# Two transformer layers on 8 cores: new orders of the pieces on four engines

## The edit

The four strings are replaced by others. No piece is added or taken away, and no other line changes. The first lines of each string, before (-) and after (+), with the whole of TensorE's and the end of VectorE's:

```diff
 TENSOR_ORDER = (
-    "foldw*2 xT0 roped*2 foldw roped*2 foldw scores values foldo roped scores foldo roped*2 foldo*2 xT0 scores "
-    "turnp roped turnp scores roped turnp scores roped turnp*2 roped outs turnp roped scores values turnp*2 roped "
-    "turnp scores*2 turnp roped outs roped turnp*2 roped turnp scores*2 turnp roped outs roped turnp*2 roped "
-    "turnp scores*2 roped turnp outs turnp*2 project0 scores*2 turnp*2 project0 turnp*2 outs scores*2 turnp*2 "
-    "outs turnp*3 outs turn2 turnp*2 up0 turnp up0 logits0 outs down0 up0*2 project0*2 down0 up0*2 cw0 down0 up0 "
-    "bias0 turn2 down0 up0 down0 logits0 down0 up0*2 down0*2 up0*2 down0 up0 down0*2 up0 down0 up0*2 down0*2 "
-    "up0*2 down0*2 up0*2 cw0 down0*3 up0 bias0 turn3 up0*2 qkv1*2 down0*2 up0*2 fill1 down0 fill1 up0 fill1*2 "
-    "down0*2 max1*2 up0*2 max1*2 up0 max1 down0 max1*2 again1 down0 max1*2 up0 max1 down0 up0*2 max1 down0*3 "
-    "max1*2 down0*2 exp1*2 max1 again1 exp1 max1 exp1 again1 max1 exp1*4 turn3 exp1*2 again1 qkv1*2 out1*2 exp1 "
-    "fill1 exp1 fill1*2 exp1*2 out1 exp1*2 fill1 max1*2 out1 max1*2 token1 max1*2 again1 max1 attn1 exp1 max1 "
-    "project1 exp1 max1 again1 exp1 max1 exp1*2 max1 exp1*2 max1 exp1 max1*2 again1 out1 exp1*2 max1*2 turn4 exp1 "
-    "out1 exp1 logits1 again1 up1 exp1*2 out1 exp1*2 up1 out1 up1 token1 down1 up1*4 attn1 cw1 up1 spread1 up1 "
-    "project1 spread1 up1*2 down1 spread1 up1 down1 up1*2 turn4 spread1 up1*2 logits1 down1*2 spread1 up1*2 "
-    "spread1 up1 down1 spread1 down1 up1*6 spread1 up1*3 down1*2 up1*2 cw1 up1 spread1 down1 up1 spread1 down1 "
-    "spread1 up1*2 spread1 down1 spread1 down1*2 spread1 down1 spread1 down1 spread1 down1*2")
+    "foldw*3 xT0 foldw roped*4 foldo values scores roped foldo scores roped foldo roped scores turnp xT0 scores "
+    "turnp roped foldo turnp roped turnp*2 roped scores turnp roped outs roped scores turnp values turnp scores "
+    "turnp roped scores turnp roped outs turnp*2 roped turnp scores*2 roped turnp*2 roped outs turnp roped "
+    "turnp*2 scores roped outs roped turnp scores*2 turnp*2 project0 scores turnp project0 turnp*2 scores outs "
+    "turnp*2 scores turnp*2 outs turnp turn2 outs turnp logits0 turnp*2 up0*2 outs up0*2 project0*2 up0*2 down0*3 "
+    "cw0 down0 bias0 up0*2 turn2 down0 up0 down0 logits0 up0*2 down0*2 up0 down0*2 up0*2 down0 up0 down0 up0 "
+    "down0 up0 down0 up0 down0*2 up0*2 down0*2 up0 cw0 down0 turn3 up0*2 bias0 qkv1*2 down0*2 up0*2 fill1 down0 "
+    "fill1*2 down0 fill1 up0*2 max1 down0 max1 up0 max1 down0 max1*2 down0 up0 max1*2 down0 max1 up0*2 max1*2 "
+    "down0 up0 max1 down0 max1 down0*2 max1 down0 again1 max1*2 exp1 again1 exp1*2 max1 exp1 again1 exp1*2 turn3 "
+    "exp1*2 again1 qkv1*2 out1 exp1*2 out1 exp1 fill1 exp1 fill1 exp1 fill1 exp1 out1 exp1*2 fill1 max1*2 out1 "
+    "max1*2 token1 max1 again1 max1 exp1 attn1 max1*2 project1 exp1 max1 again1 exp1 max1 exp1 max1*2 exp1 max1 "
+    "exp1 max1 exp1 again1 exp1 out1 exp1*2 max1*2 turn4 exp1*2 out1 again1 logits1 exp1*2 out1 exp1*2 up1*2 out1 "
+    "up1 token1 up1 down1 up1 attn1 up1*2 project1 up1*2 cw1 up1 spread1 up1*2 spread1 up1 down1*2 spread1 up1 "
+    "turn4 up1 spread1 up1 logits1 up1 spread1 down1*2 spread1 up1 down1 up1 spread1 down1 up1*6 spread1 up1*2 "
+    "down1 up1 down1 cw1 down1 up1 spread1 up1*2 spread1 down1 spread1 down1 spread1 down1 up1 spread1 up1*2 "
+    "spread1 down1*2 spread1 down1 spread1 down1*2")
 SCALAR_ORDER = (
-    "highw*2 ropek high*2 highw high values highw exps*2 foldo scale exps*2 scale*2 exps*2 scale*3 exps foldo "
-    "exps*2 scale*2 exps pair scale values exps*2 scale*2 exps*2 scale*2 pair exps*2 scale exps scale*3 exps*3 "
-    "pair scale*3 exps*2 pair exps*2 scale*4 exps*2 scale exps*2 scale*2 pair scale exps*2 pair scale exps scale "
-    "exps scale pair scale up0*2 langs0 pair experts0 up0*10 langs0 up0*4 experts0 up0*8 fill1*4 up0*3 again1 "
...
+    "highw ropek highw*3 high*2 values high foldo exps*3 scale exps scale exps scale*3 exps foldo scale exps*3 "
+    "scale*2 exps scale exps values exps scale exps pair scale exps scale*2 exps*2 scale*2 exps pair exps*2 "
+    "scale*3 exps scale pair scale exps scale exps pair scale exps*2 scale*2 exps*2 scale*2 exps*2 scale pair "
+    "exps scale exps scale exps pair scale exps scale*2 langs0 pair up0*2 pair experts0 up0*8 langs0 up0*6 "
...
 VECTOR_ORDER = (
-    "side0*9 sumw side0*2 sumw side0*2 spin*2 sum*2 sumw low*2 side1 spin side1 spin max sumw sum side1*4 low "
-    "side1 max spin max*2 side1 spin side1*2 inv side1 spin side1 inv*2 side1 max probT inv spin max probT inv "
-    "max spin inv max probT spin probT max probT inv*2 spin max probT spin inv max*2 probT*2 inv*2 spin inv max*4 "
-    "inv spin probT*2 spin probT*2 inv spin inv*2 max*3 inv spin probT*2 max spin probT spin probT inv*3 probT "
...
-    "side1*2 up1*2 side1 up1 spread1 side1*3 up1*2 side1*3 up1 side1*2 up1 spread1 end1 up1*2 spread1*3 up1*2 "
-    "spread1 up1 spread1*3 end1")
+    "sumw side0*11 sumw side1 side0 side1 side0 side1 sumw side1 sumw spin*2 sum*2 spin low*2 spin side1 sum max "
+    "side1 low spin max side1 max spin side1 inv*2 side1 max side1 spin side1 max side1 inv*2 side1 probT max inv "
+    "spin probT*2 spin inv probT max spin max*2 probT spin inv*3 max probT spin max inv probT max probT max*2 "
+    "spin probT inv*2 max*2 probT inv spin inv probT*2 spin inv probT max*2 spin max inv*2 probT max spin probT "
...
+    "up1 side1*2 up1 side1 up1 side1 up1 side1*2 up1 side1 up1 side1 spread1 side1 up1 side1*5 up1*3 side1 "
+    "spread1 up1 spread1*2 up1*2 spread1*2 up1*2 end1 spread1*2 up1 spread1 end1")
 POOL_ORDER = (
-    "loww*3 sum loww sum load0 high low high sum low sum high*2 scale low*2 foldo sum high sum*2 foldo high*2 "
-    "low*3 scale sum*2 high*2 low1*5 scale sum high sum low*3 low1*2 high low1 sum*3 high*2 scale low sum low*2 "
-    "low1*2 scale sum high*2 low high low1 low sum low high low low1*4 scale low1*2 scale*2")
+    "loww*3 load0 loww sum high sum high low sum low sum high scale low foldo sum high low foldo low1 high sum "
+    "low sum high scale low sum*2 high low high low low1 scale high sum low1 high low*2 low1*2 sum*2 high*2 sum "
+    "scale low low1 sum low low1*3 high scale high low*2 sum high low1*2 low low1 sum high sum scale low low1*2 "
+    "high low low1 scale low1 scale low1")
```

More of the change, by code:

```diff
@@ new lines @@
+VECTOR_ORDER = (
+    "sumw side0*11 sumw side1 side0 side1 side0 side1 sumw side1 sumw spin*2 sum*2 spin low*2 spin side1 sum max "
+    "side1 low spin max side1 max spin side1 inv*2 side1 max side1 spin side1 max side1 inv*2 side1 probT max inv "
+    "spin probT*2 spin inv probT max spin max*2 probT spin inv*3 max probT spin max inv probT max probT max*2 "
+    "spin probT inv*2 max*2 probT inv spin inv probT*2 spin inv probT max*2 spin max inv*2 probT max spin probT "
+    "inv*2 probT spin probT max inv max spin inv probT spin inv probT max*2 probT inv max*2 inv probT max probT "
+    "inv max inv side0*2 probT side0 probT side0 inv side0 max inv side0 max side0 probT*2 side0 inv side0 max "
+    "side0 inv side0 probT side0 probT max side0 inv side0 probT inv side0 probT side0*2 probT side0*2 probT "
[11 rows of a table added]
```

## The program it belongs to

```python
x = x + L0_attn(layernorm(x))   # LoRA projections, rope, 16 query heads, 4 key/value heads of 64
x = x + L0_ffn(layernorm(x))    # 8 experts of 512, gelu, top 2 of the router
x = x + L1_attn(layernorm(x))   # 16 heads of 8
x = x + L1_ffn(layernorm(x))    # 32 experts of 64 and a shared one of 128, silu gates, top 4 in 4 of 8 groups
# L0_attn:
attn = softmax(einsum('bhqd,bhkd->bhqk', q, k) * ATTN_SCALE)
out = _lora_proj(einsum('bhqk,bhkd->bhqd', attn, v), Wo, oA, oB)
# L1_ffn, for every expert e:
h = silu(xf @ w1e + b1e) * (xf @ w3e + b3e)
y = y + we[:, None] * (h @ w2e + b2e)
```

## The kernel as it stood

| | |
|---|---|
| time, median of 3 | 240.71 us (240.18 to 240.75) |
| profiled execution, span of the page | 238.2 us |
| spans of the 8 cores | 237.4 to 239.0 us |
| TensorE (PE) busy, matmuls | 224.8 us, 94% |
| weight loads (PEld) | 198.3 us, 83% |
| VectorE (DVE) | 184.9 us, 78% |
| ScalarE (ACT) | 149.2 us, 63% |
| GpSimd (POOL) | 72.0 us, 30% |
| chain that ended last | PE 79%, DVE 8%, POOL 4%, ACT 3%, issue 3%, DMA 2% |

### Profiler output for the unedited kernel

How to read it: one execution, slowest core, us unless ns; L and a number is a source line. 1 busy time by engine, 2 the same in 40 slices (tenths; PEclk the granted TensorE clock), 3 DMA queues, 4 the chain that set the end, 5 groups by cost and what they waited for, 6 DMA issues and landing times.

```text
span 238.2 us, 5608 instructions; the slowest of 8 cores (237.4 to 239.0 us)
## 1 busy us (share of the span) xinstructions
PE 224.8 (94%) x1910; PEld 198.3 (83%) x1910; DVE 184.9 (78%) x611; ACT 149.2 (63%) x380; POOL 72.0 (30%) x122
## 2 busy tenths in 40 slices
PE   8787899999989899999999999889989999999995
PEld 6576779778877689999999999757767699999994
DVE  5799888997798856754588785981998899899753
ACT  2338999888998985439944645648476843834310
POOL 4448999999992152000000300001200000000000
PEclk9999999999999999999999999999999999999999
DMA  5999910211015069940018302801150000000000
GB/s 142 263 244 304 339 45 1 88 49 43 3 34 190 0 199 316 182 129 1 4 18 264 91 0 96 259 0 47 44 180 1 3 0 0 3 1 3 22 0 22
DMA packets 6040, 21.62 MB, mean 91 GB/s; under 512 B 1541, under 2 KB 2910, under 8 KB 5118
## 3 DMA queue, kind: packets, MB, share of 16 engines
q1 hardware_dynamic: 4574, 10.90, 15.8%
q0 software_dynamic: 1264, 10.29, 14.9%
q10 hardware_dynamic: 176, 0.09, 0.1%
HBM read 19.97 MB, written 0.26 MB: 85 GB/s over the span
## 4 chain that ended last, share of the span: by engine, by line
PE 79%; DVE 8%; POOL 4%; ACT 3%; issue 3%; DMA 2%; ACTq 0%; POOLq 0%
PE bank L708 12%; PE bank L520 9%; PE bank L525 9%; PE bank L521 8%; PE bank L522 8%; PE bank L911 6%; PE bank L652 6%; PE bank L616 4%; PE bank L813 3%; PE bank L664 3%; PE bank L770 3%; PE bank L799 3%; PE bank L894 2%; DMA w<-in_x 2%; DVE rope_area L1691 1%
## 5 line engine op out<-in xcount | busy, mean ns | idle before, releaser
L1093 ACT ACTIVATE h_area<-bank,b 128x256 f32<-128x256 f32 x64 | 25.5, 475 | 20.8 <-PE bank L522 13.0
L708 PE MATMUL bank<-w,h_area 128*128 128x128 f32 x256 | 32.2, 276 | 0.0
L1052 ACT ACTIVATE probs<-bank,nmax 128x256 f32<-128x256 f32 x64 | 29.5, 473 | 3.9 <-DVE nmax L1417 1.9
L708 PEld LDWEIGHTS bank<-w,h_area 128*128 128x128 f32 x256 | 30.4, 192 | 0.4 <-issue 0.4
L1131 ACT ACTIVATE k_area<-bank,b 128x256 f32<-128x256 f32 x34 | 16.0, 475 | 20.5 <-PE bank L522 20.4
L520 PE MATMUL bank<-xT_l,w_h 128*128 128x256 f32 x88 | 25.7, 292 | 0.0
L1059 ACT ACTIVATE probs<-probs,rsums 128x256 f32<-128x256 f32 x56 | 24.3, 508 | 1.5 <-DVE rsums L1428 1.5
L522 PE MATMUL bank<-xT_h,w_h 128*128 128x256 f32 x88 | 24.8, 282 | 0.0
L1417 DVE TENSOR_REDUCE nmax<-bank 128x2 f32<-128x512 f32 x32 | 20.7, 681 | 2.4 <-PE bank L616 2.3
L1110 ACT ACTIVATE probs<-bank 128x512 f32<-128x512 f32 x32 | 17.7, 597 | 5.3 <-PE bank L799 5.2
L525 PE MATMUL bank<-ident,probs 128*128 128x128 f32 x128 | 18.7, 277 | 1.6 <-ACT probs L1059 1.4
(11 more groups left out here) (226 smaller groups left out, 583.1 us busy)
## 6 DMA issues: line engine op xcount, KB each, us to landing
stage<-in_w SPq DMA_DIRECT2D x4, 544.0 KB, 4.6
w_h<-in_w POOLq DMA_DIRECT2D x1, 2176.0 KB, 11.4
stage<-in_w SPq DMA_DIRECT2D x4, 512.0 KB, 5.0
w<-in_w SPq DMA_DIRECT2D x1, 2048.0 KB, 15.5
w_0h<-in_w POOLq DMA_DIRECT2D x1, 2048.0 KB, 10.1
w_0l<-in_zeros POOLq DMA_DIRECT2D x1, 2048.0 KB, 9.2
wqkv<-in_zeros POOLq DMA_DIRECT2D x1, 1536.0 KB, 17.2
w<-in_w SPq DMA_DIRECT2D x1, 1088.0 KB, 8.3
```

Source lines behind the costliest of these rows:

```text
L708: mm = pe.matmul(bank[4 + ee % 2][:, t * D:(t + 1) * D], hT[:, (ee % 2) * 4 + c, t * P:(t + 1) * P], w2_0[:, 4 * (ee % E0) + c, :], start= ...
L1052: act.activation(prob[:, i % 4, t, :], s_bank(i)[:, t * S:(t + 1) * S], ACT.Exp, bias=nmax[:, i % 4, t:t + 1], accum_out=psums[:, i % 4, t ...
L1093: act.activation(hT[:, c % 8, :], bank[n % 2][:, c % 2 * S:(c % 2 + 1) * S], ACT.Gelu, bias=b1_0[:, c % C0:c % C0 + 1]).then_inc(hid0_read ...
```

## Forecast, written ahead of the run

TensorE was taken to bound the kernel, its 225.57 us busy staying at full clock; a sixth of 9.67 us of winnable idle time, 1.6 us, came off 240.7 us, giving 239.1 us, range 237.0 to 241.2.

## On the chip

Change in run time: +1.4%.

| | before | after |
|---|---|---|
| ratio of the times, 95% interval | 1 | 1.0142 (1.0112 to 1.0173) |
| times of the runs compared | 240.18 to 241.58 us | 244.08 and 244.75 us |
| spans of the 8 cores | 237.4 to 239.0 us | 240.3 to 243.0 us |
| mean granted clock of TensorE, by core | 0.999 to 1.000 | 0.985 to 0.993 |
| TensorE busy (page) | 224.8 us, 94% | 228.0 us, 94% |

The changed kernel is slower by 1.4%, 3.4 us. In some executions, of the kernel before the change too, two or more cores of a die are held at a clock of 0.82 to 0.88 and the time is some 16 to 24 us longer, as in two of the four of the changed kernel (262.5 and 262.8 us); the ratios and medians leave these out.

A forecast was written before the change was run, and what follows sets the result against it.

The forecast's parts named there:

- That TensorE bounds the kernel and that the idle time can be won by order: Whole kernel: TensorE busy 225.57 of 238.20 us; an order can win only the idle 12.63 us, of which 9.67 is left.
- the sixth of the idle time: Guessed share of the 9.67 us of TensorE idle time, start and end waits excluded, taken as recovered: 1.6 us.
- The 1.10 us at the very start: First 6 us: TensorE idle 1.10 us, read as waiting for the first loads and not to be won.
- the waits for scaled probabilities: 1.4 us of TensorE idle in 2 waits, cited as examples of the short waits in the two main stages.
- the two stages named: 12 to 24 us and 156 to 180 us, said to hold most of the idle time: 2.28 and 2.96 us.
- That the busy time of TensorE stays, at full clock: Whole kernel: no instruction removed or added, so the 225.57 us busy stay, except a small overlap, at full granted clock.
- That the orders of the other engines count only where they release TensorE: Whole kernel: changed orders of VectorE, ScalarE and GpSimd matter only where they release TensorE; no separate size given.
- That a short wait can only be moved or filled: Mainly the two main stages: no single swap closes the short waits; each needs another ready piece with a free bank.
- The way to the other side that was named: 54 to 72 us: rigid orders double the 1.16 us idle, main stages give nothing, 241.9 us; slower had chance 0.18.

## Afterwards

### Why the prediction was wrong

The change made the kernel 1.4% slower, and the main cause is the new order of the start. With the first 33 us in the old order and all else new the kernel takes 0.9924 of the time before (0.9893 to 0.9954); with the start new as well, 1.0142. The start costs 5.2 us, and the rest of the change gains 1.8. In the start the layer norm comes 3.7 us late, one VectorE subtraction takes 3.2 us instead of 0.4, TensorE stands idle for 3.3 us behind it, and then it runs at half clock.

**That TensorE bounds the kernel and that the idle time can be won by order: right, for the later stages.** With the old start kept, the median is 238.87 us, beside the 239.1 that was predicted for the whole change, and a gain of 1.8 us beside the 1.6 that was taken. That nearness is luck: the sixth of the idle time that gave 1.6 us was a guess, and it was taken of the start as well. The gain was said to be likeliest at 12 to 24 and 156 to 180 us. The change left more idle time in both: 3.40 us against 2.28, and 3.35 against 2.96.

**Two readings of the rows were wrong too, without moving the sum.** The 1.10 us at the very start are not a wait for loads: TensorE waits 1.1 us for GpSimd to zero a tile, and the matmuls that follow until 5.7 us multiply zeros. And the waits for scaled probabilities lie at 54 to 108 us, not in the two stages named; at 12 to 24 us TensorE waited 1.1 us for a rotary multiplication of VectorE and 0.8 us for weights from GpSimd.

**That the busy time of TensorE stays, at full clock: this is the step that failed first.** The clock was taken as a constant since it read 1.000 before. It is a result of the schedule. After the change TensorE stood idle for 3.3 us before the first scores, and the granted clock was 0.50 and 0.52 (0.50 is 1.2 GHz) in the windows at 21 to 24 and 24 to 27 us while TensorE was busy in every microsecond of them. Its busy time over the whole kernel rose from 225.57 to 228.05 us. With zero matmuls put into the idle places, and the first scores within 0.1 us as late on the same core, the clock stayed at 0.999 or 1.000 and the kernel took 1.0030 of the time before instead of 1.0142. So the half clock is 1.1%, 2.7 us, about half of what the start costs. The Trainium skill, "TensorE: Matmul & The Clock Gate", section "What's actually happening", says that "the default state is throttled, and activity releases the throttle"; the rows of this kernel agree, 0.50 after the idle stretch and 1.00 where the stretch was filled.

**That the orders of the other engines count only where they release TensorE: true, but the place was in the diff and was passed over.** The new string of VectorE begins with `sumw`, the old one with nine steps of the layer norm. The first weight sum waits until 6.70 us for its matmuls, with either string. Behind it instead of ahead of it, the norm began 3.7 us later (7.04 against 3.30), and the first rotary product 3.8 us later (13.03 against 9.25). Putting only the norm back gave 0.4% (1.0103 of the time before): small, for the next item came along with it.

**That a short wait can only be moved or filled: a fixed duration was assumed for each instruction.** The first low half, what is left of a value without its rounded high half, is a VectorE subtraction of 0.42 us before the change and of 3.17 us after it, since two GpSimd subtractions of 1.28 and 1.27 us now run beside it. With GpSimd held back until VectorE had its halves it took 0.41 us again, and the one comparable time was 241.6 us, against 244.1 and 244.8. Even then the clash only moved on: two small VectorE instructions of the next layer norm took 2.16 us instead of 0.34. The Trainium skill, "SBUF — State Buffer", section "Who interferes with whom", says that a VectorE instruction with two SBUF inputs contends with a GpSimd instruction that reads SBUF, and that the port pair they share is "an exclusive lock". This trace agrees: the subtraction has two SBUF inputs and ends 0.29 us after GpSimd's second one. It also shows that the block lasted over two GpSimd instructions in a row.

**The way to the other side that was named: wrong stage.** Slower was given a chance of 0.18, by doubled gaps at 54 to 72 us, and the 241.9 us that this gave lay outside the stated range of 237.0 to 241.2. TensorE had no gap there after the change (18.00 of 18.00 us busy). The loss was made in the first 36 us.

What stays open: with the layer norm first and GpSimd held back the kernel takes 1.0019 of the time before, and 2.3 us remain to the kernel with the old start. The moved clash and a transpose of x that begins at 9.53 us instead of 7.72 are parts of it whose shares were not measured. Which later stage yields the 1.8 us of gain was not isolated either.

### What to carry to other kernels

Read a new order from its first entries: whatever an in-order engine takes first decides what can hide the first long wait, and here a wait of 3.95 us had the layer norm behind it instead of in it. A schedule search over fixed durations sees neither the clock nor two engines in each other's way: compare its forecast with the trace stage by stage, and keep a stage in the old order where the new one shows a longer instruction or a lower granted clock. An idle stretch of TensorE that lets the clock fall can be worth filling with matmuls that compute nothing, if there is no other work to put there; here it gave 2.7 us. And when an instruction of GpSimd is moved out of VectorE's way, look at what it lands beside: the old order had it beside VectorE instructions that read PSUM, where neither was slowed.

### What the runs showed of the hardware

- The same VectorE subtraction of 128x256 float32, both inputs in SBUF, took 0.41 to 0.42 us alone and 3.16 to 3.18 us beside two GpSimd subtractions of 128x512 that lasted 2.5 us together, on all eight cores of the changed kernel and in three further kernels that kept the clash.
- Size does not protect a VectorE instruction: two of 128x1 float32, with SBUF inputs alone, took 2.16 us beside the same GpSimd subtractions and 0.34 us without them. Instructions of 0.68 us that read PSUM were not slowed beside them.
- After an idle stretch of 3.3 us the granted clock of TensorE was 0.50, with TensorE busy throughout the windows from 21 to 27 us. Ten matmuls more in the idle places saved 2.7 us. With the layer norm first and GpSimd held back no wait after the first 12 us was longer than 1.8 us; four of eight cores still showed 0.50 to 0.73 at 21 to 24 us, and four kept the full clock.
